# One-maximum choosing, pair sums on GpSimd and repeated matmuls on TensorE in a four-layer sandwich kernel

## What was changed

- TensorE repeats a matmul of 256 columns into a bank that nobody reads at that time: 49 of them in the first front unit (bank 5), and one after each head's transposes in tiles 14 and 15 (bank 0).
- In tiles 0 to 7 GpSimd adds the finished grids of heads 2 and 3, and of 6 and 7. TensorE transposes the sum once instead of both.
- Choosing: the best pair and the second best are written directly from the lists' own bests, the runner-up of each list is taken out of the scores in the bank, and one maximum over 81 candidates then gives the eight that are left. The removal and the second maximum are gone. Two compares, a scaled addition and five small reductions on VectorE are new; the inner candidates, the ten differences and the last logarithms go from VectorE to GpSimd.
- VectorE masks four heads in tiles 8 to 15, instead of two in tiles 6 to 15.
- The carried memsets on VectorE and one step of the waits on x_normed fall away, and the order strings are new. The letters S (sums) and C (choosing) are added on GpSimd.

```diff
 TOPK = 10
 SLOTS = 4
-FIRST_SHARED = 6
-DVE_HEADS = (3, 7)
+FIRST_SHARED = 8
+DVE_HEADS = 1, 3, 5, 7
 def by_dve(n):
     return n // HX >= FIRST_SHARED and n % HX in DVE_HEADS
+SUMMED_TILES = 0, 8
+SUMMED_HEADS = 2, 6
+def summed(n):
+    return SUMMED_TILES[0] <= n // HX < SUMMED_TILES[1] and n % HX in SUMMED_HEADS
+WARM_FRONT = dict(n1T=5, q0=1, k=1, v=1, kv=4, att=6, o0=18, xqT=1, f=12)
+WARM_FROM = 14
 def share(n, dve):
     return sum(by_dve(m) == dve for m in range(n))
-CHOOSE_STEPS = 8
 LISTS = 2 * HX
+LISTED, CHOSEN = LISTS, LISTS + 8 + HX
+CHOOSE_STEPS = CHOSEN + 1
 INNER = 4
-NCAND = 2 * NS + INNER * INNER
+NCAND = 2 * NS + INNER * INNER + 1
...
-        cand_rest = sb("cand_rest", [P, HX, NCAND])
-        top = sb("top", [P, 2, HX, 16])
+        leading = sb("leading", [P, 2, HX, 2, NS])
+        cross = sb("cross", [P, HX, 2])
+        top = sb("top", [P, SLOTS, HX, TOPK])
...
                                            s[:, 2 * h + 1, :].unsqueeze(1).broadcast_to([P, NS, NS]),
                                            ALU.add).then_inc(X["grid_done"], 1)
+            def choosing():
+                for k in range(TILES):
+                    pairs = best[:, :, :].rearrange("p (h l) n -> p h l n", l=2)
+                    tp = top[:, k % SLOTS, :, :]
+                    yield k, "inner"
+                    pool.wait_ge(X["chosen"], k * CHOOSE_STEPS + LISTED)
+                    pool.tensor_tensor(
+                        cand[:, :, 2 * NS:NCAND - 1].rearrange("p h (i j) -> p h i j", i=INNER),
+                        pairs[:, :, 1, 1:1 + INNER].unsqueeze(3).broadcast_to([P, HX, INNER, INNER]),
+                        pairs[:, :, 0, 1:1 + INNER].unsqueeze(2).broadcast_to([P, HX, INNER, INNER]), ALU.add)\
+                        .then_inc(X["inner_done"], 1)
+                    yield k, "top_d"
+                    pool.wait_ge(X["chosen"], k * CHOOSE_STEPS + CHOSEN)
+                    if k:
+                        pool.wait_ge(X["top_exp"], k)
+                    pool.tensor_tensor(top_d[:, :, :], tp, tp[:, :, 0:1].broadcast_to([P, HX, TOPK]), ALU.subtract)\
+                        .then_inc(X["top_sub"], 1)
+                    yield k, "last_log"
+                    pool.wait_ge(X["top_sub"], k + 1)
+                    pool.wait_ge(X["chosen"], (k + 1) * CHOOSE_STEPS)
+                    pool.wait_ge(X["ln_z"], k + 1)
+                    pool.tensor_tensor(last_log[:, k % SLOTS, :], top_d[:, :, TOPK - 1], log_norm[:, :], ALU.subtract)\
+                        .then_inc(X["last_log"], 1)
+                    if k >= FIRST_SHARED:
+                        pool.wait_ge(X["last_log"], k + 1)
+                        pool.tensor_tensor(log_whole[:, k % SLOTS, :], last_log[:, k % SLOTS, :],
+                                           neg_last[:, k % SLOTS, :], ALU.add).then_inc(X["log_whole"], 1)
+            def sums():
+                pairs = [n for n in range(TILES * HX) if summed(n)]
+                for n in pairs:
+                    yield n // HX, f"sum{n % HX}"
+                    pool.wait_ge(X["prob_done"], share(n + 2, False))
+                    a, b = grid[:, n % GB, :, :], grid[:, (n + 1) % GB, :, :]
+                    pool.tensor_tensor(a, a, b, ALU.add).then_inc(X["pair_done"], 1)
             def last_norm():
                 for k in range(TILES):
                     yield k, "root"
...
                                        ALU.pow).then_inc(X["rstd_x"], 1)
                     yield k, "x4"
-                    pool.wait_ge(X["x_normed"], k + 2)
+                    pool.wait_ge(X["x_normed"], k + 1)
                     pool.wait_ge(L["ld_moe"], 64)
                     pool.tensor_tensor(x3[:, k, :], x3[:, k, :], x_nrm[:, :], ALU.add)\
                         .then_inc(X["x4_done"], 1)
...
                 steps.end()
             def choosing():
-                st = Steps(dve, X["chosen"], 0, TILES * (LISTS + 3 * HX + 1 + 1))
+                st = Steps(dve, X["chosen"], 0, TILES * CHOOSE_STEPS)
                 did, need = st.did, st.need
-                def choose(k, i):
-
+                for k in range(TILES):
                     s = scores[:, k % 2, :, :]
-                    tp = top[:, k % 2, :, :]
+                    in_bank = ps[:, 7, :].rearrange("p (h l n) -> p h l n", h=HX, l=2)
+                    tp = top[:, k % SLOTS, :, :]
                     pairs = best[:, :, :].rearrange("p (h l) n -> p h l n", l=2)
-                    if i == 0:
-                        dve.wait_ge(X["s_sb"], k + 1)
-                        for j in range(LISTS):
...
-                        choose(k, i)
+                    own = best[:, :, :].rearrange("p (h l) n -> p h (l n)", l=2)
+                    def spread(n):
+                        return pairs[:, :, :, n:n + 1].broadcast_to([P, HX, 2, NS])
+                    yield k, "lists"
+                    dve.wait_ge(X["s_sb"], k + 1)
+                    for j in range(LISTS):
+                        did(V.max(best[:, j ^ 1, :], s[:, j, :]))
+                    yield k, "leading"
+                    need()
+                    seconds = leading[:, k % 2, :, :, :]
+                    for l in range(2):
+                        did(V.tensor_tensor(seconds[:, :, l, :], in_bank[:, :, l, :],
+                                            pairs[:, :, 1 - l, 1:2].broadcast_to([P, HX, NS]), ALU.is_ge))
+                    yield k, "lowered"
+                    need()
+                    did(V.scalar_tensor_tensor(ps[:, 7, :], seconds.rearrange("p h l n -> p (h l n)"), LOWEST,
+                                               ps[:, 7, :], ALU.mult, ALU.add))
+                    yield k, "cand"
+                    need()
+                    V.tensor_tensor(cand[:, :, 0:2 * NS].rearrange("p h (l n) -> p h l n", l=2), in_bank, spread(0),
+                                    ALU.add).then_inc(X["cand_done"], 1)
+                    yield k, "cross"
+                    for n, out_, start in ((0, tp[:, :, 0], 0), (1, cross[:, :, 0], 1), (2, cross[:, :, 1], 0)):
+                        stride = (8, 7, 9)[n]
+                        did(V.tensor_reduce(out_, own[:, :, start:start + stride + 1:stride], axis=AX.X, op=ALU.add))
+                    need()
+                    did(V.tensor_reduce(tp[:, :, 1], cross[:, :, :], axis=AX.X, op=ALU.max))
+                    did(V.tensor_reduce(cand[:, :, NCAND - 1], cross[:, :, :], axis=AX.X, op=ALU.min))
+                    yield k, "rest"
+                    need()
+                    dve.wait_ge(X["cand_done"], k + 1)
+                    dve.wait_ge(X["inner_done"], k + 1)
+                    for h in range(HX):
+                        did(V.max(tp[:, h, 2:TOPK], cand[:, h, :]))
+                    need()
+                    did(V.tensor_reduce(neg_last[:, k % SLOTS, :], tp[:, :, TOPK - 1:TOPK], axis=AX.X, op=ALU.max, negate=True))
+                    yield k, "norm"
+                    dve.wait_ge(X["top_exp"], k + 1)
+                    V.tensor_reduce(norm[:, :], top_e[:, :, :], axis=AX.X, op=ALU.add).then_inc(X["z"], 1)
                 st.end()
             def masks():
...
                     k, h = n // HX, n % HX
                     yield k, f"mask{h}"
                     dve.wait_ge(X["power_done"], i + 1)
-                    dve.wait_ge(X["lasts"], k - FIRST_SHARED + 1)
+                    dve.wait_ge(X["chosen"], k * CHOOSE_STEPS + CHOSEN)
                     V.scalar_tensor_tensor(flat(grid[:, n % GB, :, :]), flat(grid[:, n % GB, :, :]),
-                                           last[:, k % SLOTS, h:h + 1], powers, ALU.is_ge, ALU.mult)\
+                                           top[:, k % SLOTS, h, TOPK - 1:TOPK], powers, ALU.is_ge, ALU.mult)\
                         .then_inc(X["masked"], 1)
             def queries():
...
                 pe.wait_ge(C["ready"], 1)
                 tr(ps[:, 7, 0:P], flat(quantised_w[:, :, :]), ident[:, :]).then_inc(C["wT_in"], 1)
+            def keep_warm(bank):
+                mm(ps[:, bank, 0:256], ident[:, :], w_qkv[:, 0:256], start=True, stop=True)
             def queries(u):
                 yield u, "a3T"
                 pe.wait_ge(S["a3"], u + 1)
                 if u:
                     pe.wait_ge(X["cand_done"], T * u)
-                    pe.wait_ge(X["x_normed"], T * u - 1)
+                if u > 1:
+                    pe.wait_ge(X["x_normed"], T * u - 2)
                 transpose_tiles(7, y, S["a3T_ps"])
                 yield u, "qx"
                 pe.wait_ge(L["ld_moe"], 64)
...
                         pe.wait_ge(X["h_gelu"], u * EC // 2 + i)
                     elif u:
                         pe.wait_ge(X["cand_done"], T * u + 1)
-                        pe.wait_ge(X["x_normed"], T * u)
+                        pe.wait_ge(X["x_normed"], T * u - 1)
                     else:
                         pe.wait_ge(X["cand_done"], 1)
                     for n in range(2):
...
```

(68 more changed lines are left out.)

## What the kernel has to compute

```python
q = (x @ Wq + bq).reshape(B, S, 8, 32)
s1 = jnp.einsum('bshd,nd->bshn', q[..., :16], K1)      # 32 scores
s2 = jnp.einsum('bshd,nd->bshn', q[..., 16:], K2)      # 32 scores
v1, i1 = top_k(s1, 10); v2, i2 = top_k(s2, 10)
all_scores = v1[..., :, None] + v2[..., None, :]
vals, best = top_k(all_scores.reshape(B, S, 8, 100), 10)
h = jnp.einsum('bsd,bshkd->bshk', x, W_down[expert_idx])
h = gelu(h) * softmax(vals)
out = jnp.einsum('bshk,bshkd->bsd', h, W_up[expert_idx])
```

## Where the time went without the edit

| | |
|---|---|
| time, median of 3 (lowest, highest) | 598.24 us (598.04, 599.98) |
| profiled execution: its time, its span | 598.24 us, 596.1 us |
| TensorE matmul busy | 488.7 us (82%), 2827 instructions |
| VectorE busy | 451.4 us (76%), 1711 |
| ScalarE busy | 447.6 us (75%), 600 |
| GpSimd busy | 354.8 us (60%), 274 |
| cut on ScalarE, L543, and exponential, L564 | 108 each, mean 1138 ns |
| exponential into PSUM, L560, and VectorE mask, L836 | 20 each, mean 1104 and 1275 ns |
| best eight of 80 candidates on VectorE, L794 and L803 | 128 each, 19.8 us each |
| ten differences, L806, and last logarithm, L818, on VectorE | 16 each, mean 617 and 610 ns |

### Profiler output for the unedited kernel

How to read it: one execution, slowest core, us unless ns; L and a number is a source line. 1 busy time by engine, 2 the same in 40 slices (tenths; PEclk the granted TensorE clock), 3 DMA queues, 4 the chain that set the end, 5 groups by cost and what they waited for, 6 DMA issues and landing times.

```text
span 596.1 us, 8677 instructions
## 1 busy us (share of the span) xinstructions
PE 488.7 (82%) x2827; PEld 398.4 (67%) x2827; DVE 451.4 (76%) x1711; ACT 447.6 (75%) x600; POOL 354.8 (60%) x274
## 2 busy tenths in 40 slices
PE   4248779768899999997998998999998989677575
PEld 2126447546688778777877777887777778566475
DVE  4655867999898998763999978979875984885642
ACT  3215154369899987889789888989999897886891
POOL 3310142287676578176359557696846597599670
PEclk9999899999999999997999999999998989788988
DMA  6100000000000000000000000000000000000000
GB/s 186 46 0 1 18 1 1 0 19 1 2 1 1 2 0 10 1 1 1 1 1 10 1 2 0 12 1 1 10 1 1 2 10 0 1 9 1 0 10 9
DMA packets 8141, 5.56 MB, mean 9 GB/s; under 512 B 1681, under 2 KB 7714, under 8 KB 8098
## 3 DMA queue, kind: packets, MB, share of 16 engines
q1 hardware_dynamic: 8098, 5.03, 2.9%
HBM read 3.98 MB, written 1.05 MB: 8 GB/s over the span
## 4 chain that ended last, share of the span: by engine, by line
DVE 34%; PE 22%; ACT 19%; POOL 12%; issue 11%; DMA 0%; ACTq 0%; POOLq 0%; DVEq 0%
POOL grid L411 6%; ACT grid L543 4%; ACT grid L564 3%; PE ps L1239 3%; DVE cand_rest L799 3%; PE ps L1181 3%; DVE best L779 2%; PE ps L1359 2%; DVE bn L878 2%; DVE top L803 2%; DVE top L794 2%; POOL rstd L434 2%; POOL qs L464 2%; PE ps L1435 2%; PE ps L1211 2%
## 5 line engine op out<-in xcount | busy, mean ns | idle before, releaser
L411 POOL TENSOR_TENSOR grid<-scores 128x1024 f32<-128x1024 f32 x128 | 242.8, 1917 | 37.5 <-PE ps L1239 31.1
L1239 PE MATMUL ps<-ident,grid 128*128 128x128 f32 x1024 | 132.0, 279 | 15.8 <-DVE grid L836 11.7
L1239 PEld LDWEIGHTS ps<-ident,grid 128*128 128x128 f32 x1024 | 119.6, 144 | 27.4 <-DVE grid L836 13.2
L543 ACT ACTIVATE grid<-grid,neg_last 128x1024 f32<-128x1024 f32 x108 | 119.4, 1138 | 1.2 <-DVE last_log L818 1.0
L564 ACT ACTIVATE grid<-grid,last_log 128x1024 f32<-128x1024 f32 x108 | 120.2, 1138 | 0.2
L434 POOL TENSOR_TENSOR rstd<-var_eps,neg_half 128x4 f32<-128x4 f32 (+2 forms) x25 | 28.8, 1152 | 81.0 <-DVE var_eps L886 72.3
L464 POOL TENSOR_TENSOR qs<-qs,rms 128x512 f32<-128x512 f32 x32 | 41.1, 1288 | 25.3 <-ACT rms L676 25.3
L1211 PE MATMUL ps<-w_up,hT 128*128 128x128 f32 x256 | 37.5, 309 | 8.1 <-DVE hT L860 8.1
L1181 PE MATMUL ps<-a3T,w_downT 128*128 128x256 f32 x128 | 37.5, 419 | 6.5 <-ACT gl L511 5.5
L1211 PEld LDWEIGHTS ps<-w_up,hT 128*128 128x128 f32 x256 | 35.9, 223 | 10.2 <-DVE hT L860 9.6
L1403 PE MATMUL ps<-att,v_bd 128*128 128x256 f32 x128 | 37.1, 392 | 6.1 <-DVE att L1087 5.9
(11 more groups left out here) (205 smaller groups left out, 1044.6 us busy)
## 6 DMA issues: line engine op xcount, KB each, us to landing
out<-x SPq DMA_DIRECT2D x8, 128.0 KB, 1.8
xin<-in_L_attn_x SPq DMA_DIRECT2D x3, 256.0 KB, 2.9
qs<-in_L_attn_Wq SPq DMA_DIRECT2D x1, 512.0 KB
qs<-in_L_attn_Wo SPq DMA_DIRECT2D x1, 512.0 KB
w_downT<-in_L_ffn_W_down SPq DMA_DIRECT2D x1, 512.0 KB, 4.6
w_up<-in_L_ffn_W_up SPq DMA_DIRECT2D x1, 512.0 KB, 5.8
xin<-in_L_attn_x SPq DMA_DIRECT2D x2, 128.0 KB, 2.2
w_qkv<-in_L_attn_Wqkv SPq DMA_DIRECT2D x1, 192.0 KB, 2.3
```

Of the source, the lines that this page charges most:

```text
L411: pool.tensor_tensor(grid[:, n % GB, :, :], s[:, 2 * h, :].unsqueeze(2).broadcast_to([P, NS, NS]), s[:, 2 * h + 1, :].unsqueeze(1).broadca ...
L543: nc.scalar.activation(g, g, ACT.Prelu, bias=neg_last[:, k % SLOTS, h:h + 1], alpha=STEEP).then_inc(X["cut_done"], 1)
L1239: last = mm(ps[:, 5 + c // 4, (c % 4) * P:(c % 4 + 1) * P], w[:, c * P:(c + 1) * P], ident[:, :], is_transpose=True, start=(h == 0 and c % ...
```

## Forecast, written ahead of the run

TensorE was taken to set the pace from 130 to 480 us, chains of waits before and after. Terms 10 + 5 + 4 + 3 = 22 us off 598 gave 576, stated as 577 us, range 565 to 592.

## Timing with the edit

Faster: a run takes 4.3% less time than it did.

The changed kernel takes 572.93 us (median of 4, 572.37 to 574.22) against 598.74 us before (also a median of 4): ratio 0.957, 95% interval 0.9546 to 0.9594, 25.8 us less. Its profiled execution has a span of 572.5 us against 596.1 us.

A forecast was written before the change was run, and what follows sets the result against it.

The forecast's parts named there:

- TensorE sets the pace between 130 and 480 us: Middle of the kernel: TensorE is the limit, so dropping 16 of 128 head transposes (16 us) gives 10 us.
- ScalarE's relief is worth 5 us: Later tiles: four masked heads replace two, ScalarE loses about 14 us of work, worth about 5 us.
- VectorE loses 40 us: Choosing and masks: removals and second maximum go, compares, reductions and 12 masks come; some 40 us less work on VectorE.
- GpSimd can carry its new work: GpSimd gains 16 sums (31 us) and some 30 us of small steps; 27 of 100 us free should carry them.
- The strongest way to a slower kernel: GpSimd inside the choosing chain makes grids and thresholds late, bank 7 held longer: 607 us; slower given 0.08.
- The repeats give 7 us: Repeated matmuls quicken TensorE: about 4 us at the front, about 3 us in the last two tiles.

## Afterwards

### Why the time was forecast well while several terms were not

The forecast was 577 us; 572.9 us were measured. That the sum came out near is luck: terms that were too large made up for one that was too small and one that was missing.

**The main cause.** The gain hangs on the choosing, and in it on the place of three small steps (inner candidates, ten differences, last logarithms), which VectorE no longer does. With everything else of the change kept and two of them, the inner candidates and the differences, put back on VectorE, the kernel takes 605.4 us, 32.5 us more. In the old order, with nothing else of the change than the choosing, moving the three to GpSimd brings 602.3 us down to 592.0, 10.2 us less; the shorter algorithm by itself costs about 5 us (602.3 against 597.0), so that the whole choosing alone gives 5.9 us (598.0 to 592.0). What weighs is that VectorE waits for GpSimd inside these steps, as shown below: put back, the two steps hold VectorE for 37.6 us, of which 29 are such waiting. The profile's chain of the work that ended last agrees. Its shares by engine before, after, and with the two steps put back:

```profile
DVE 34%; PE 22%; ACT 19%; POOL 12%; issue 11%; DMA 0%; ACTq 0%; POOLq 0%; DVEq 0%
```
```profile
ACT 24%; POOL 21%; DVE 18%; PE 12%; issue 8%; POOLq 0%; DVEq 0%; ACTq 0%
```
```profile
DVE 32%; ACT 18%; PE 17%; issue 9%; POOL 8%; POOLq 0%; DVEq 0%; ACTq 0%
```

The other parts, each taken out of the kernel after: two masked heads instead of four in tiles 8 to 15, 583.7 us, 10.8 us more; no pair sums, 3.7 us more; no repeated matmuls, 2.2 us more, hardly clear of noise. These amounts are not to be added up. With the old choosing in the new order (two maxima and the removal, inner candidates on VectorE) the kernel takes 615.2 us, and with the masks, sums and repeats undone as well 617.6: there the three together are worth 2.4 us, and both times are above those of the kernel before. So of the 25.8 us the choosing alone gives 5.9, and the other 20 come from the masks, the sums, the repeats and the new order together, on top of it; they are not told apart further.

**TensorE sets the pace between 130 and 480 us, so that 16 fewer transposes give 10 us: this step failed.** With the sums gone and both heads transposed again the kernel took 3.7 us more, net of the 37.9 us of sums that GpSimd was spared. In the kernel after TensorE isn't the engine that the others wait for: with the transposes back it worked 186.7 instead of 180.7 of 200 us, and ScalarE 187 in both. In the kernel before it was busy for 93 of 100 us from 300 us on, but of the chain of waits between 130 and 480 us only 73 of 350 us are TensorE's, against 111 of VectorE, 80 of ScalarE and 49 of GpSimd (the chain's pieces added up by engine). The prediction saw ScalarE close behind (89.8 of 100 us) and still gave most of the credit to TensorE.

**ScalarE's relief is worth 5 us: mechanism right, size too small.** Going back from four masked heads to two in tiles 8 to 15 costs 10.8 us. That moves 16 heads, the change 12, so its own worth is about 8 us (an estimate, 10.8 x 12/16). ScalarE's busy time in all fell by 9.3 us (447.6 to 438.3), where about 14 were expected. In the hundred microseconds from 403 ScalarE was the busiest engine of the kernel before, 93.2 of 99.8 us; a stretch chosen at 300 us didn't show that:

```profile
403.30:503.10 99.80, 90.63 (x551) 76.52 (x552) 77.13 (x307) 93.23 (x118) 71.89 (x50) 0.97 0.01 4
```

**VectorE loses 40 us, with no gain of its own: the amount was too large, and its worth was missing.** VectorE fell by 29.5 us (451.4 to 421.9), 12 more masks (15.3 us) included. The prediction's sum has no term for the choosing. The runs show two opposite ones: in the old order the shorter algorithm on VectorE costs 5 us, the steps' move to GpSimd gives 10 (602.3 to 592.0 us). The first is likely the bank: the compares and the lowering (2 x 0.42 and 0.69 us) stand ahead of the step that frees PSUM bank 7, and from ScalarE's copy of the scores to the end of that step the 16 tiles took 103 us instead of 81 in all; that was not tried by itself. The second is a wait that was in the trace before and was not read. The timeline of the kernel before, around 529 us:

```profile
527.16 5.71 POOL L411 TENSOR_TENSOR grid<-scores 128x1024 f32<-128x1024 f32 x3
...
529.31 1.78 DVE L786 TENSOR_TENSOR cand<-best 128x128 f32<-128x128 f32 x1
531.13 1.25 DVE L794 MAX8 top<-cand 128x8 f32<-128x80 f32 x8
```

An addition that takes 0.28 us elsewhere takes 1.78 us and ends 0.1 us after GpSimd's second grid addition, at 530.98. The means of the groups give it away: three VectorE lines with two operands in SBUF, of 128, 80 and 8 elements, all have a mean near 0.62 us, while their shortest ones take 0.28, 0.21 and 0.15:

```profile
L786 DVE TENSOR_TENSOR cand<-best x16: 280/282/1779, 112.5 to 559.1; 128x128 f32<-128x128 f32 x16
```
```profile
L806 DVE TENSOR_TENSOR top_d<-top x16: 211/236/1762, 123.8 to 563.8; 128x80 f32<-128x80 f32 x16
```
```profile
L818 DVE SCALAR_TENSOR_TENSOR last_log<-log_norm,top_d x16: 146/282/1923, 128.0 to 566.7; 128x8 f32<-128x8 f32 x16
```

That is 29.7 us of busy time (10.0, 9.9 and 9.8), of which about 19 us are waiting (29.7 less 16 times 0.28, 0.21 and 0.15). A busy engine can be a waiting one. By the Trainium skill, page "SBUF — State Buffer", section "SBUF: two separate sides", VectorE (when an instruction has two SBUF inputs) and a GpSimd instruction that reads SBUF contend for a shared port pair that is an "exclusive lock, not a bandwidth split": whichever starts first keeps it for its whole instruction. The trace agrees: of the 48 steps of these three lines 19 took longer than their shortest by more than 0.06 us, and each of the 19 ended a fixed time after the end of a GpSimd instruction, 0.15, 0.10 and 0.03 us by line. In the kernel after, where GpSimd is busy for 71% instead of 60%, the same steps would be worse off: put back on VectorE the inner candidates rise to 1.57 us each, and the kernel to 605.4 us. That the pair sums, by filling GpSimd, raise the price of such steps fits this, but was not tried by itself.

**GpSimd can carry its new work: right, with both terms off.** It went from 354.8 to 405.9 us, 51 us more where 61 were expected: the 16 sums took 37.9 us and not 31, since each costs 2.37 us and not a grid's 1.92, and the small steps 17.0 us and not 30. Its waits for TensorE before the grids shrank from 31.1 to 3.9 us. The strongest way to a slower kernel, GpSimd late inside the choosing chain, did not come: in these short steps it waits for VectorE (7.6 and 7.4 us), not the reverse (0.5 us).

**The repeats give 7 us: too much.** They give about 2. Their mechanism is seen: around 41 us four matmuls take 1.13 us with the repeats and 2.08 without. The granted clock reads 1.00 for both, but the trace's first clock record, a rise to full speed, stands at 48.4 us in the kernel before, at 53.0 without the repeats and at 10.5 in the kernel after: ahead of it the 1.00 means only that there is no record. By the Trainium skill, page "TensorE: Matmul & The Clock Gate", section "Seeing it yourself", clock events of traces have been seen to be unreliable. Here the records that exist fit the durations, and where they are missing the durations, a factor of two apart as 1.2 and 2.4 GHz are, decide. Two things limit the gain. The first five repeats are themselves at the low level, 4.31 us, and push the first real matmul behind them from 7.36 to 10.60 us:

```profile
6.46 4.31 PE L1185 MATMUL ps<-w_qkv,ident 128*128 128x256 f32 x10
10.60 0.59 PE L1311 MATMUL ps<-aT,w_qkv 128*128 128x256 f32 x2
```

And in the last tile the repeats change nothing: with all of them gone the last up-projection still took 2.05 us, against 3.60 in the kernel before. Only the third last was at the low level without them (3.50 us against 1.95). Why the clock stayed up at the end without the repeats was not tried by itself.

### What to carry to other kernels

Ask of the second busiest engine what it does in each stage: 93% against 90% busy says nothing about which one the others wait for, and here the work taken from the first was worth 0.2 us for each us (with sums on GpSimd as its price), that taken from the second 0.6. The chain of waits, added up by engine for the stretch, would have put VectorE ahead of both. Look at shortest and mean of small VectorE steps with two SBUF operands: if the mean doesn't scale with their size, they may be standing for GpSimd, which the timeline settles, and here such steps of 0.2 to 0.4 us were better off on GpSimd itself. An order of instructions that was made for one set of durations is not neutral: the same choosing gave 6 us put into the old order and cost 42 us undone in the new one, so price a part from both sides.

### What the runs showed of the hardware that was not expected

- A VectorE addition of 128 elements with both operands in SBUF took 0.28 us with GpSimd at rest, 1.57 us on average beside a GpSimd that is 65% busy, and 5.44 us at worst: that one, the only such case of the 16, let two more GpSimd instructions go ahead of it after the one that it had met.
- Steps with one operand in PSUM didn't show this: the masks (1,024 elements, the exponentials in PSUM) took 1262 to 1282 ns in all 20 cases of the kernel before, with GpSimd at work beside 18 of them.
- The same three small steps take 0.43, 0.32 and 0.21 us on GpSimd, less than their means on VectorE (0.62, 0.62 and 0.61 us).
- Adding two full grids costs GpSimd 2.37 us, adding two broadcast lists to a grid of the same size 1.92 us.
